# The order of VectorE's work at the end of a unit: tree of maxima, input split and Householder step

## The diff under test

In the last group (g = 7) VectorE does the second tree of maxima before it splits the input of unit u+3 (`cut_input`). In iterations 5 to 8 the lone pair of scores at g = 6 is taken in the first third of the group and no longer in the last. In iterations 0 to 4 the Householder step of g = 7 moves on VectorE behind the second divide, and on GpSimd behind the deviation at the start of the next iteration. The number of clock-keeping matmuls before the transposes of the maxima goes from 6 to 4 (iterations 5 to 8) and from 4 to 3 (later ones), and GpSimd's `gated_mlp` moves from g = 6 to g = 7 in iteration 8.

```diff
 def scores_at(u, g, i):
-        done = ((0, 0, 0, 0), (0, 0, 0, 1), (0, 1, 1, 2))[n]
+        alone = mlp_end(u) > 3 and g > NE + 1
+        done = ((0, 0, 0, 0), (0, 1, 1, 1) if alone else (0, 0, 0, 1), (0, 1, 1, 2))[n]
+    def step_behind(u, g):
+        return u <= B and g == H // 2 - 1
 def idle_at(u):
         if u <= 2 * B:
-            return {"s": {}, "t3": 6 if u == B + 1 else 2, "nm": 6, "proj": 2}
-        return {"s": {(1, 2): 4} if u == NU - 2 else {}, "t3": 6, "nm": 4, "proj": 4}
+            return {"s": {}, "t3": 6 if u == B + 1 else 2, "nm": 4, "proj": 2}
+        return {"s": {(1, 2): 4} if u == NU - 2 else {}, "t3": 6, "nm": 3, "proj": 4}
 # GpSimd
                     deviation(LN_ORDER.index((2, u - 1)))
+                if u >= 1 and step_behind(u - 1, H // 2 - 1):
+                    for name in rotation_jobs(u - 1, H // 2 - 1)[0]:
+                        rotation(name)
                 for g in range(H // 2):
-                    if u < NU:
+                    if u < NU and not step_behind(u, g):
                         for name in rotation_jobs(u, g)[0]:
                             rotation(name)
...
-                    if u < NU and g == GATED_AT[1] and EXPERTS[u // B] == 1:
+                    if u < NU and g == GATED_AT[1] + several(u) and EXPERTS[u // B] == 1:
                         gated_mlp(u)
 # VectorE
-                    if g == H // 2 - 1 and u + 3 < NU:
-                        cut_input(u + 3)
                     for i in range(3):
                         if u + 1 < NU:
                             for h in scores_at(u, g, i)[::2]:
                                 maxima(u + 1, h)
                             if i == 0 and g in ODD_AT:
                                 odd_maxima(u + 1, *ODD_AT[g])
+                        if i == 0 and g == H // 2 - 1 and u + 3 < NU:
+                            cut_input(u + 3)
...
-                        if i == 0 and u < NU:
+                        if i == 0 and u < NU and not step_behind(u, g):
                             for name in rotation_jobs(u, g)[0]:
...
                 if u < NU:
                     divide(u, OG - 1)
+                if step_behind(u, H // 2 - 1):
+                    for name in rotation_jobs(u, H // 2 - 1)[0]:
+                        rotation(name)
```

## What the kernel has to compute

```python
def layer(x, c, ...):                     # L0, L2: one MLP; L1: 4 experts, the best 2 per token
    sh1, sc1, g1, sh2, sc2, g2 = split(silu(c) @ W_ada + b_ada, 6)
    h = layernorm(x) * (1 + sc1) + sh1
    q, k, v = heads(h @ W_qkv + b_qkv)    # 16 heads of 9; L2 also normalises q and k per head
    attn = softmax(q @ k.T * 9 ** -0.5)
    x = x + g1 * ((attn @ v) @ W_proj + b_proj)
    h = layernorm(x) * (1 + sc2) + sh2
    return x + g2 * (gelu(h @ W1 + b1) @ W2 + b2)

def rotation(x, cond, P, W, b):           # L3
    U, _ = qr(P)                          # P: 144 x 64
    R = expm(skew(silu(cond) @ W.T + b))  # one 64 x 64 rotation per sequence
    z = x @ U
    return x + (z @ R - z) @ U.T
```

## Where the time went without the edit

| | before |
|---|---|
| median of 3 runs | 639.55 us (639.37 to 640.13) |
| profiled execution, its own time | 642.18 us |
| its span | 640.4 us |
| TensorE matmul / weight load busy | 502.4 / 329.4 us |
| VectorE busy | 449.4 us (70%) |
| ScalarE busy | 314.6 us (49%) |
| GpSimd busy | 276.1 us (43%) |
| mean granted TensorE clock | 0.883 of full |
| TensorE's waits for the last tree (L1833 <- L1282) | 19.5 us, 10 times |

### Profiler output for the unedited kernel

The page is one execution under the profiler, slowest core; times in us unless marked ns, Lnnn a source line. Parts: engine busy times, 40 slices in busy tenths (PEclk is TensorE's granted clock), DMA queues, the critical chain, the costliest instruction groups (busy, mean ns, idle before and its releaser), DMA issues.

```text
span 640.4 us, 12075 instructions
## 1 busy us (share of the span) xinstructions
PE 502.4 (78%) x3990; PEld 329.4 (51%) x3990; DVE 449.4 (70%) x1411; ACT 314.6 (49%) x451; POOL 276.1 (43%) x658
## 2 busy tenths in 40 slices
PE   4666778758668588799878958987996887898887
PEld 2322235445445355466555745655674654665554
DVE  7567888887798788774667686586767667556452
ACT  1343235425617436348638746873784374263521
POOL 4501276676656666645344362554336343110100
PEclk9996658888979888699979979996899699799998
DMA  6626416302102002011000020011002002000000
GB/s 161 182 63 178 135 30 179 105 26 66 34 2 79 8 10 76 2 33 53 1 2 2 10 75 1 2 57 30 1 10 76 2 0 66 21 1 2 3 10 28
DMA packets 47519, 29.11 MB, mean 45 GB/s; under 512 B 6036, under 2 KB 45534, under 8 KB 47332
## 3 DMA queue, kind: packets, MB, share of 16 engines
q1 hardware_dynamic: 46648, 27.98, 15.6%
q10 hardware_dynamic: 810, 0.37, 0.2%
HBM read 22.28 MB, written 5.94 MB: 44 GB/s over the span
## 4 chain that ended last, share of the span: by engine, by line
PE 25%; DVE 18%; issue 7%; POOL 3%; ACT 2%; POOLq 0%; DVEq 0%; ACTq 0%
PE D L2057 5%; PE A L2034 5%; PE O L1860 3%; PE D L1692 2%; DVE Pt L1335 2%; DVE sc L1280 1%; DVE nm L1270 1%; PE D L1808 1%; PE A L2039 1%; PE D L1791 1%; PE D L2070 1%; DVE xh L1204 1%; POOL rstd L793 1%; DVE nm L1282 1%; PE D L1732 1%
## 5 line engine op out<-in xcount | busy, mean ns | idle before, releaser
L1058 ACT ACTIVATE PT<-A 128x1024 f32<-128x1024 f32 x96 | 98.2, 1023 | 72.5 <-PE A L1846 71.8
L1692 PE MATMUL D<-ident 128*128 128x128 f32 x512 | 83.6, 321 | 20.2 <-DVE nm L1270 19.9
L975 ACT CAST sc<-D 128x512 bf16<-128x512 f32 x96 | 56.0, 583 | 83.3 <-PE D L1808 76.3
L1692 PEld LDWEIGHTS D<-ident 128*128 128x128 f32 x512 | 73.8, 226 | 32.8 <-DVE nm L1270 23.9
L841 POOL TENSOR_SCALAR qsc<-vb 64x1 f32<-64x1 f32 x64 | 19.4, 303 | 163.8 <-DVE vb L1472 163.8
L2034 PE MATMUL A<-h2T,W 128*128 128x256 f32 (+1 forms) x240 | 79.1, 422 | 1.5 <-ACT G L1007 1.4
L1270 DVE TENSOR_REDUCE nm<-D 128x2 bf16<-128x512 f32 x96 | 66.2, 692 | 18.3 <-PE D L1808 10.0
L1808 PE MATMUL D<-KS,QS 54*128 54x256 bf16 x352 | 37.9, 294 | 38.2 <-DVE nm L1270 27.5
L1860 PE MATMUL O<-PT,V 128*32 128x256 f32 x768 | 63.7, 454 | 1.0 <-ACT PT L1058 0.5
L1335 DVE SCALAR_TENSOR_TENSOR Pt<-vb,qsc,Pt 64x143 f32<-64x143 f32 (+31 forms) x64 | 33.4, 522 | 28.1 <-POOL qsc L850 27.9
L793 POOL TENSOR_TENSOR rstd<-ve,mhalf 128x2 f32<-128x2 f32 x24 | 17.0, 708 | 78.4 <-DVE ve L1196 78.4
(11 more groups left out here) (281 smaller groups left out, 1026.6 us busy)
## 6 DMA issues: line engine op xcount, KB each, us to landing
parts_scratch<-parts SPq DMA_DIRECT2D x36, 144.0 KB
QS<-parts_scratch SPq DMA_DIRECT2D x144, 36.0 KB
KS<-parts_scratch SPq DMA_DIRECT2D x134, 36.0 KB
W<-in_L_cond_w_dram SPq DMA_DIRECT2D x10, 288.0 KB
gates<-gates_scratch SPq DMA_DIRECT2D x3, 576.0 KB, 6.1
W<-in_L_cond_W_dram SPq DMA_DIRECT2D x1, 1134.0 KB
WF<-in_L_cond_w_dram SPq DMA_DIRECT2D x5, 216.0 KB
x<-in_x_dram SPq DMA_DIRECT2D x4, 144.0 KB, 3.9
```

What stands on the lines that cost most here:

```text
L975: release(nc.scalar.copy(sc[:, h // 2, :, :], D(name)[:, :].rearrange("p (n k) -> p n k", n=NT)), name)
L1058: release(nc.scalar.activation(PT[:, n % NPT, :, :], A(name)[:, :, :], ACT.Exp, scale=SCALE), name)
L1692: mm(into, ident[:, :], ident[:, :], start=True, stop=True)
```

## Expected

VectorE was taken to bound the end of unit 5; four units (5 to 8) at 0.9 us gave 639.55 - 3.6 = 635.95 us, put at 636.4 us because some would meet other waits; range 633.0 to 640.0 us.

## Measured

The kernel now needs 0.86% more time.

The changed kernel is slower: 645.76 us (645.61 to 646.12, 4 runs) against 639.84 us (4 runs) for the kernel before, a ratio of 1.0086 with a 95% interval of 1.0062 to 1.0111. The forecast was 636.4 us with a range of 633.0 to 640.0 us.

A forecast was written before the change was run, and what follows sets the result against it.

The forecast's parts named there:

- The order of lone maximum, tree and split: End of units 5 to 8: lone maximum fills VectorE's 0.82 us wait, tree precedes split; divide about 0.9 us earlier each.
- the sum: Whole kernel: four units of 0.9 us give 3.6 us, 639.55 to 635.95 us; nothing counted for units 0 to 4.
- The five early units: Units 0 to 4: GpSimd's late scalars hold VectorE's next first step within 0.1 us of its old end; nothing counted.
- a wait of 0.60 us: At 204.13 us in the kernel before: VectorE already waits for GpSimd, cited for the early units' zero gain.
- The residual: End of unit 2, after the second divide: row update falls from 1.54 to 0.3 us, residual starts up to 1.5 us earlier.
- The strongest way to a slower kernel: First five units lose about 1 us each, late units give half of 3.6 us: 642.8 us; slower by over 0.2%: 0.14.
- The split behind the tree: End of units 5 to 8: tree runs before the split, values are done before the divide, its 0.28 us wait falls away.

## Looking back

### Why the forecast was wrong

The main cause of the measured loss is an order on GpSimd. GpSimd works out the scalars that VectorE's next Householder step needs, and also the deviation that its normalisation needs. The change put the scalars of the moved step behind the next deviation, and VectorE, which does everything in program order, ran into the missing result at the first step of iterations 1 to 4: idle 2.50 us each time. With these two pieces exchanged on GpSimd, and the rest of the change as it is, the kernel took 636.05 us instead of 645.76 us (the kernel before: 640.39 us beside it). With the whole step put back in front of the divide it took 636.93 us. So the place of the step on VectorE neither costs nor wins anything that these times show.

Point by point:

- *The order of lone maximum, tree and split makes iterations 5 to 8 shorter by 0.9 us each.* The direction and, for iterations 5 to 7, the size held: with the step back in its old place they got shorter by 1.05, 0.75 and 1.40 us. (In the changed kernel iteration 5, which still has the end of a moved step, got 0.88 us longer, the next two 0.80 and 1.80 us shorter.) VectorE's wait for the deviation at the end of unit 5 fell from 0.82 to 0.22 us, and TensorE's waits for the tree of maxima from 19.5 to 4.9 us. The lone maximum ahead of the normalisation did not give this by itself: done alone it left iterations 5 to 7 as they were, so that the gain there needs the tree ahead of the split (or the fewer clock-keeping matmuls, which were not tried alone). The size was too small in iteration 8. There TensorE waited 3.73 us, in front of the next input's transposes, for a lone maximum that stood behind the normalisation and a Householder step on VectorE. The lone pair first, done alone, gave 4.1 us in that iteration and 2.4 us in the next, where TensorE was granted the full clock in place of half of it, and 0.6% of the whole (636.3 us against 640.39 us). The forecast had priced all four units from unit 5, which doesn't have this wait. From iteration 6 to 9 the changed kernel got back 11 us, against 3.6 us in the sum.
- *The five early units give nothing and take nothing, as the late step on GpSimd uses up the earlier divide.* This is the step that failed. It saw that VectorE would wait for GpSimd's scalars, but took the wait for no longer than the time won ahead of it: the first step of the next unit was to end within 0.1 us of where it did. At the start of iteration 1 its row update ended 1.9 us later than before (109.19 for 107.33 us), though VectorE had begun this end of a unit 0.9 us earlier, and by iteration 4 the changed kernel was 13 us behind. The forecast took a wait of 0.60 us in the kernel before as the sign that VectorE was near that edge already. But that was the second step of the unit; in front of the first, at 199.08 us, VectorE had not waited. Four terms were missing or mis-sized, each of them in rows:
  - The residual was expected to start up to 1.5 us earlier. In units 0 to 3 the second divide won 0.8 to 0.9 us on the first, but the residual, which now stands behind the step on VectorE, won nothing: at the end of unit 0 it began 0.88 us earlier than before (101.64 for 102.52 us), no more than the unit's first divide already had (0.91 us).
  - The multiplication of W2g, which used to stretch a row update to 1.54 us, now ran beside the last operation of the input split, 2.33 us instead of 0.48 us. TensorE waits for that result. Tree and split in the new order, with the step in its old place, were 3.3 us behind by iteration 4, in one execution.
  - GpSimd's third parts (the last bf16 pieces of q and k) used to run beside the normalisation. They now ran behind the scalars and so beside the very update that had waited for them: 1.86 us instead of 0.35 us.
  - TensorE stood idle for 5.34 us, 1.38 us before the change, and came back at the lower clock: 0.57 granted in the 8 us that follow, 1.00 before, and 1.06 us for a pair of fc1's matmuls in place of 0.60 us. The Trainium skill ("TensorE: Matmul & The Clock Gate", section "What's actually happening") has two levels of that clock, 1.2 and 2.4 GHz, set by how busy TensorE has been; the pairs of 1.06 and 0.60 us, 1.8 times apart, fit that. TensorE's work from behind the wait to the end of fc1 took 6.44 us in place of 3.73 us, so that the clock added an estimated 2.7 us there to the 1.9 us that VectorE was late; a part of it was made up later in the iteration. With 16 matmuls put into that wait the stretch took 5.24 us and the kernel 643.44 us, 2.3 us less than the changed one. The intervals of the two overlap a little and the clock was only half held, so the clock's share of the loss stays an estimate.
- *The strongest way to a slower kernel: GpSimd's late step pushes the early units back by 1 us each.* The right place and direction, at a third of the size: 3.0 to 4.2 us an iteration in iterations 1 to 4, 14.8 us together, against 5.0 us. A slower kernel was given a chance of 14%.
- *The split behind the tree* was priced for units 5 to 8 alone. In the early units it wins nothing and meets W2g, as said above.

What stays open: the moved step alone, on the kernel before, cost 18.8 us, but only 8.8 us on top of the other parts. Up to the second divide of iteration 5 the traces show 15.9 us and 11.7 us; why the other parts soften it was not tested. What the W2g multiplication and the third parts cost by their timing alone was not tested either, only read from rows. The smaller number of clock-keeping matmuls and the later multiplication of W2g in iteration 8 were never run alone, so the rest of the gain of the later iterations can't be shared out between them, the tree and the lone maxima. That the later iterations won three times what was forecast is no merit of the forecast: its sum had neither the wait of 3.73 us in iteration 8 nor the clock in iteration 9.

### What to carry to other kernels

Moving a step on one engine moves its partner's half on the other engine too, and that half needs a place in that engine's program order by when its input is ready and when its result is wanted: here GpSimd idled 6.05 us in front of the deviation while the input of the scalars lay ready for the last 2.4 us of it. A VectorE operation that is stretched by a GpSimd operation is not cured by moving it: whatever VectorE then does in that window gets stretched instead, so look for what comes to stand there and whether another engine waits for it. And a gain seen at the end of one unit has to be priced in each unit it acts on: the lone maxima first gave nothing by themselves in iterations 5 to 7 and 4.1 us in iteration 8.

### What the runs showed of the hardware

In the rows shown here a VectorE operation with two inputs in SBUF that met a GpSimd operation ended just behind it, however short it was by itself. The row update of 0.35 us took 1.86 us and ended at 109.19 us, GpSimd's third parts at 109.03 us; it took 1.84 to 1.86 us at all four places of the changed kernel. The last operation of the split, 0.48 us by itself, took 2.33 us and ended at 196.72 us, the multiplications of W2g at 196.45 us; it took 2.33 to 2.35 us at all four places. The Trainium skill ("SBUF — State Buffer", section "SBUF: two separate sides") calls the port pair that the two share "an exclusive lock, not a bandwidth split", for VectorE operations with two SBUF inputs or in a 2-port mode, and gives it to whichever operation starts first. These rows agree with the lock, but not with the order of the starts: by the profile the split's operation had begun 0.22 us before the multiplication (194.39 and 194.61 us) and still ended behind it. It also stayed blocked over two GpSimd operations in a row. That need not be: with the step in its old place the same update took 1.25 us and ended at 106.99 us, behind the first of the two third-part operations (106.84 us) and ahead of the second (107.53 us).

TensorE can be busy in all of a stretch and be granted only half the clock: 9.00 of 9 us busy at 0.50, in the kernel before, from 543 to 552 us. In the kernel with only the lone maxima moved it was busy for 6.40 of 9 us at 1.00 in the same part of the iteration.
